# Relative attention: rounds of four batches and steps of 64 queries in place of rounds of two batches and steps of 128

## The edit

A round now holds four batches (64 head rows), a step a quarter of the queries (64) of a round: 4 rounds of 4 steps. One placement matmul has 64 columns, and there are half as many; so with those of the table rows. The key products and the value products have 64 columns in place of 128, and there are twice as many. The queries of a round are no longer held whole: two buffers of 64 queries each form a ring, and each chunk is filled by six reads from device memory, each issued after the one before has landed. The keys of a round are one buffer of twice the size, refilled after the last scores of a round. Two pairs of batches are projected ahead of the first step, the other six inside the first two steps of rounds 0 to 2. Stored queries are laid out by chunk, in pieces of 64. All steps are written out, without a hardware loop. The diff, cut to its core:

```diff
     NS = 2
-    R = B // NS
-    BH = NS * H
+    NP = 2
+    NB = NP * NS
+    R = B // NB
+    BH = NB * H
+    CQ = S // 4
+    STEPS = R * 4
+    PAIRS = B // NS
+    HC = BH // 2
     NJ = 2 * S
     CLIP = (rk_t.shape[1] - 1) // 2
     LEFT = S - 1 - CLIP
...
-        q6, k6 = sb("q6", [PR, BH, S], BF16), sb("k6", [PR, BH, S], BF16)
+        q6, k6 = [sb(f"q6_{n}", [PR, BH, CQ], BF16) for n in range(2)], sb("k6", [PR, BH, S], BF16)
 
         VC = DH + 1
         v_new, v_all = sb("v_new", [P, NT, BH, DH], F32), sb("v_all", [P, NT * BH * VC + 32 - VC], F32)
         v1 = v_all[:, 0:NT * BH * VC].rearrange("p (t h c) -> p t h c", t=NT, c=VC)
-        score = [sb(f"score{t}", [P, NT, BH, P], F32) for t in range(NT)]
-        row_max, shift = sb("row_max", [P, BH], F32), sb("shift", [2 * BH, P], BF16)
-        w2_raw, w2 = sb("w2_raw", [P, BH, 32], F32), sb("w2", [P, BH // 4, P], F32)
-        avT = sb("avT", [P, BH // 4, P], F32)
-        rden, att = sb("rden", [P, BH], F32), sb("att", [P, BH, DH], F32)
+        score = [sb(f"score{t}", [P, NT, HC, 2 * CQ], F32) for t in range(2)]
+        by_query = [a[:].rearrange("p k c (b q) -> p k (c b) q", b=2) for a in score]
+        row_max, shift = sb("row_max", [P, HC], F32), sb("shift", [2 * HC, P], BF16)
+        NG, NQ = BH // 4, CQ // 4
+        w2_raw, w2 = sb("w2_raw", [P, 4, NG, NQ], F32), sb("w2", [P, 4, NG, NQ], F32)
+        avT = sb("avT", [P, NG, CQ], F32)
+        rden, att = sb("rden", [P, HC], F32), sb("att", [P, HC, DH], F32)
         attT = att[:].rearrange("p h d -> p (h d)")
-        x_out = sb("x_out", [P, NS, D], F32)
+        x_out = sb("x_out", [P, NP, D], F32)
...
+        pack_i = pack.rearrange("(i s) n e t -> i (s n e t)", s=NB)
+        half = 3 * NB * D * S
+        query_parts = pack_i[:, 0:half].rearrange("i (c n s e p q) -> i n s e p c q", c=4, n=3, s=NB, e=ND, p=P)
+        query_rows = pack_i[:, 0:half].rearrange("i (c n s e d w) -> i c n d (s e) w", c=4, n=3, s=NB, e=ND, d=DH)
+        key_parts = pack_i[:, half:].rearrange("i (n d s e h t) -> i n d s e h t", n=3, d=DH, s=NB, e=ND, h=HE)
+        key_rows = pack_i[:, half:].rearrange("i (m w) -> i m w", m=3 * DH)
+
+        def pairs_through(h):
+            return NP + sum(1 for g in range(h + 1) if g % 4 < NP and g // 4 + 1 < R)
+
+        def run(step):
+
+            for h in range(-1, STEPS + 1):
+                step(h, front=h + 1 < STEPS, back=0 <= h < STEPS, tail=h >= 1,
+                     project_next=h >= 0 and h % 4 < NP and h // 4 + 1 < R)
...
-            def take_queries(i, first=False):
-
-                sp.wait_ge(packed_out, START + i * 288 + 288)
-                if not first:
-                    sp.wait_ge(scored, START + i * (2 * CH))
+                    sp.wait_ge(done, START + u * 8 + s * 4 + 2 * k + 2)
+                    for e in range(ND):
+                        if k == 0:
+                            sp.dma_start(query_parts[i, n, b, e], q_parts[n][:, e, :].rearrange("p (c q) -> p c q", q=CQ))\
+                                .then_inc(packed_out, 16)
+                        else:
+                            sp.dma_start(key_parts[i, n, :, b, e], k_parts[n][:, e, :]).then_inc(packed_out, 16)
+
+            def take_queries(g):
+
+                sp.wait_ge(packed_out, START + 192 * NB * (g // 4 + 1))
+                if g >= 2:
+                    sp.wait_ge(scored, START + CH * (g - 1))
                 for n, part in enumerate(Q_PARTS):
-                    sp.wait_ge(packed_q[n % 2], START + 48 * i + 16 * (n // 2))
-                    sp.dma_start(heads_of(q6[n * DH:(n + 1) * DH]), rows_of(pack_i[i, part])).then_inc(packed_q[n % 2], 16)
+                    sp.wait_ge(packed_q, START + 96 * g + 16 * n)
+                    sp.dma_start(q6[g % 2][n * DH:(n + 1) * DH].rearrange("d (m h) q -> d m (h q)", h=HE),
+                                 query_rows[g // 4, g % 4, part]).then_inc(packed_q, 16)
 
             def take_keys(i, which):
+                if i:
+                    sp.wait_ge(scored, START + 4 * CH * i)
                 for r in which:
                     n, many = KEY_READS[r]
                     sp.wait_ge(packed_k, START + 16 * NR * i + 16 * r)
-                    first = (3 + K_PARTS[n]) * DH
+                    first = K_PARTS[n] * DH
                     sp.dma_start(k6[n * DH:(n + many) * DH].rearrange("p h t -> p (h t)"),
                                  key_rows[i, first:first + many * DH]).then_inc(packed_k, 16)
...
-            load(0, 1)
-            for s in range(NS):
-                for k in range(2):
-                    pack_parts(0, s, k)
-            take_queries(0, first=True)
+            for u in range(NP):
+                if u:
+                    load(u, 0)
+                load(u, 1)
+                for s in range(NS):
+                    for k in range(2):
+                        pack_parts(u, s, k)
+            take_queries(0)
             take_keys(0, FIRST_KEYS)
             take_keys(0, LAST_KEYS)
-
-            def step(i, t, front=True, back=True, tail=True, project_next=False):
-                h = 2 * i + t
+            take_queries(1)
+
+            def step(h, front, back, tail, project_next):
+                i, t = divmod(h, 4)
+                u = NP * (i + 1) + t
                 if tail:
-                    sp.wait_ge(out_written, START + 16 * (h - 1))
-                    sp.dma_start(x_out[:], res_rows[i - 1 + t, 1 - t]).then_inc(res_loaded, 16)
+                    sp.wait_ge(out_written, START + 32 * (h - 1))
+                    for s in range(NS):
+                        sp.dma_start(halves[s], res_rows[(h - 1) // 4, (h - 1) % 4, s]).then_inc(res_loaded, 16)
+                if back and h + 2 < STEPS:
+                    take_queries(h + 2)
                 if project_next:
-                    load(i + 1, 1)
+                    load(u, 1)
                     for k in range(2):
-                        pack_parts(i + 1, 0, k)
+                        pack_parts(u, 0, k)
                 if tail:
                     sp.wait_ge(out_ready, START + (h - 1) + 1)
-                    sp.dma_start(o_rows[i - 1 + t, 1 - t], x_out[:]).then_inc(out_written, 16)
+                    for s in range(NS):
+                        sp.dma_start(o_rows[(h - 1) // 4, (h - 1) % 4, s], halves[s]).then_inc(out_written, 16)
                 if project_next:
                     for k in range(2):
-                        pack_parts(i + 1, 1, k)
-                    take_queries(i + 1)
+                        pack_parts(u, 1, k)
+                keys_next = back and t == 2 and i + 1 < R
+                if keys_next:
                     take_keys(i + 1, FIRST_KEYS)
                 if back:
 
                     sp.wait_ge(w2_copied, START + 2 * h + 2)
                     for j in range(4):
                         for q in range(4):
-                            sp.dma_start(w2[32 * j:32 * j + DH, :, 32 * q:32 * q + 32],
-                                         w2_raw[32 * q:32 * q + DH, :, :].rearrange("p (g j) q -> p g j q", j=4)[:, :, j, :])\
-                                .then_inc(w2_moved, 16)
-                if project_next:
+                            sp.dma_start(w2[32 * j:32 * j + DH, q], w2_raw[32 * q:32 * q + DH, j]).then_inc(w2_moved, 16)
+                if keys_next:
                     take_keys(i + 1, LAST_KEYS)
 
-            run(sp, step)
-            sp.wait_ge(out_written, START + 16 * NT * R)
+            run(step)
...
-                        for n in range(16):
-                            q = q_first + 16 * (c % 8) + n
-                            j = (c // 8) * P - q + S - 1
-                            ins = pe.matmul(ps_s[c % 2][:].rearrange("p (h q) -> p q h", h=BH)[:, n, :], rk6[:, j:j + P], q6[:, :, q],
+                        for n in range(8):
+                            q = 8 * (c % 8) + n
+                            j = (c // 8) * P - (q_first + q) + S - 1
+                            ins = pe.matmul(ps_s[c % 2][:].rearrange("p (h q) -> p q h", h=BH)[:, n, :], rk6[:, j:j + P], q_now[:, :, q],
...
-                        k, h0 = c // 8, 4 * (c % 8)
-                        if c == 0 and t == 1:
-                            pe.wait_ge(packed_k, START + 16 * NR * (i + 1) + 16 * NR)
+                        k, h0 = c // 8, 8 * (c % 8)
+                        if c == 0 and (h + 1) % 4 == 0:
+                            pe.wait_ge(packed_k, START + 16 * NR * ((h + 1) // 4 + 1))
                         if c < 2:
                             pe.wait_ge(place_copied, START + CH * (h + 1) + 15 + c)
                         else:
                             pe.wait_ge(added, START + CH * (h + 1) + c - 1)
-                        for n in range(4):
-                            ins = pe.matmul(ps_s[c % 2][:, n * P:(n + 1) * P], k6[:, h0 + n, k * P:(k + 1) * P],
```

(113 more changed lines are left out.)

204 lines of the change are left out of this document (93 added, 111 removed).

## What the kernel has to compute

```python
def _L1_xattn_ref(q, k, v, Wq, bq, Wk, bk, Wv, bv, Wo, bo, rk_table, rv_table):
    ...
    qk = jnp.einsum('bhqd,bhkd->bhqk', qh, kh)
    r_k = _rel_emb(rk_table, Sq, Sk)
    q_rk = jnp.einsum('bhqd,qkd->bhqk', qh, r_k)
    attn = jax.nn.softmax((qk + q_rk) / scale, axis=-1)
    w1 = jnp.einsum('bhqk,bhkd->bhqd', attn, vh)
    r_v = _rel_emb(rv_table, Sq, Sk)
    w2 = jnp.einsum('bhqk,qkd->bhqd', attn, r_v)
    out = (w1 + w2).transpose(0, 2, 1, 3).reshape(B, Sq, E)
    return out @ Wo.T + bo
```

## Baseline

| | before |
|---|---|
| time, median of 3 runs | 2757.48 us (2740.9 to 2767.61) |
| the profiled execution | 2750.35 us, span 2748.6 us |
| PE busy | 2021.1 us, 74% of the span |
| DVE busy | 1272.9 us, 46% |
| ACT busy | 836.6 us, 30% |
| L1411 PE placement, 4096 matmuls | 266.2 us busy, mean 237 ns |
| L1488 PE table rows, 8192 records | 180.3 us busy, mean 261 ns |
| L1442 PE keys times queries, 1024 matmuls | 101.9 us busy, mean 237 ns |

### Profiler output for the unedited kernel

The page is one execution under the profiler, slowest core; times in us unless marked ns, Lnnn a source line. Parts: engine busy times, 40 slices in busy tenths (PEclk is TensorE's granted clock), DMA queues, the critical chain, the costliest instruction groups (busy, mean ns, idle before and its releaser), DMA issues. The chain is left out here.

```text
span 2748.6 us, 62616 instructions
## 1 busy us (share of the span) xinstructions
PE 2021.1 (74%) x25379; PEld 1548.4 (56%) x25380; DVE 1272.9 (46%) x2419; ACT 836.6 (30%) x1484; POOL 560.1 (20%) x523
## 2 busy tenths in 40 slices
PE   4777777773776488988888888988837767676773
PEld 3444555442666366777767776767625545454552
DVE  3444444443775165655555555555536652111112
ACT  2233333331221233434343433434205541111110
POOL 1111111110000010101010101111010007888881
PEclk8888899886787667989788979797867768988885
DMA  4455444542121513232232323141012115556556
GB/s 92 81 92 100 85 86 88 93 91 68 46 69 63 136 37 59 56 60 63 48 71 41 79 42 80 39 78 24 18 44 67 61 55 137 116 130 126 131 114 192
DMA packets 253461, 216.84 MB, mean 79 GB/s; under 512 B 70484, under 2 KB 234814, under 8 KB 252336
## 3 DMA queue, kind: packets, MB, share of 16 engines
q1 hardware_dynamic: 219088, 178.48, 28.8%
q0 software_dynamic: 24576, 27.05, 5.8%
q10 hardware_dynamic: 9568, 7.87, 0.9%
HBM read 147.08 MB, written 72.45 MB: 80 GB/s over the span
## 5 line engine op out<-in xcount | busy, mean ns | idle before, releaser
L1411 PE MATMUL r_ps_s<-r_q,r_rk 96*128 96x32 bf16 x4096 | 266.2, 237 | 33.7 <-DMA r_q<-parts_scratch 19.7
L1411 PEld LDWEIGHTS r_ps_s<-r_q,r_rk 96*128 96x128 bf16 x4096 | 248.7, 123 | 59.3 <-issue 51.9
L1488 PE MATMUL r_ps_b<-r_score,r_rv 128*32 128x32 f32 x8192 | 180.3, 261 | 57.7 <-issue 57.7
L1178 DVE TENSOR_TENSOR r_score<-r_score,r_ps_t 128x1024 f32<-128x1024 f32 x128 | 154.6, 1217 | 119.2 <-PE r_ps_t L1422 119.2
L1286 ACT ACTIVATE r_score<-r_ps_s 128x512 f32<-128x512 f32 x256 | 152.9, 597 | 165.2 <-PE r_ps_s L1411 163.0
L1488 PEld LDWEIGHTS r_ps_b<-r_score,r_rv 128*32 128x32 f32 x8192 | 154.6, 136 | 82.3 <-issue 82.1
L1199 DVE TENSOR_TENSOR r_score<-r_ps_s,r_score 128x512 f32<-128x512 f32 x256 | 163.0, 683 | 42.3 <-PE r_ps_s L1442 40.7
L1966 DVE TENSOR_TENSOR e_hT<-e_sil,e_ps_gu 128x256 f32<-128x256 f32 x64 | 27.0, 421 | 320.9 <-ACT e_sil L1988 174.5
L1927 POOL DMA_INDIRECT e_rows<-rows_w_scratch,k_token x128 | 135.4, 1058 | 99.2 <-DVE e_h_last L1954 60.4
L313 DVE TENSOR_REDUCE a_row_max<-a_ps_s 128x2 f32<-128x512 f32 (+1 forms) x192 | 127.3, 685 | 59.8 <-PE a_ps_s L478 55.2
L1995 ACT ACTIVATE e_y<-e_ps_y,e_rows 128x256 f32<-128x256 f32 x128 | 53.7, 471 | 322.0 <-DMA base_scratch<-e_y,k_token 159.0
(11 more groups left out here) (295 smaller groups left out, 4275.1 us busy)
## 6 DMA issues: line engine op xcount, KB each, us to landing
a_q<-parts_scratch SPq DMA_DIRECT2D x96, 128.0 KB, 4.1
a_k<-parts_scratch SPq DMA_DIRECT2D x96, 128.0 KB, 4.2
r_q<-parts_scratch SPq DMA_DIRECT2D x48, 256.0 KB, 5.1
e_wg<-in_L_ffn_expert_wg SPq DMA_DIRECT2D x64, 128.0 KB
e_wu<-in_L_ffn_expert_wu SPq DMA_DIRECT2D x64, 128.0 KB
e_wd<-in_L_ffn_expert_wd SPq DMA_DIRECT2D x64, 128.0 KB
r_k<-parts_scratch SPq DMA_DIRECT2D x8, 768.0 KB, 10.0
rows_w_scratch<-m_row SPq DMA_DIRECT2D x8, 640.0 KB, 3.2
```

Source lines behind the costliest of these rows:

```text
L1178: dve.tensor_tensor(part, part, bcast(ps_t[m % 2][:], NT), ALU.add).then_inc(shifted, 1)
L1411: ins = pe.matmul(ps_s[c % 2][:].rearrange("p (h q) -> p q h", h=BH)[:, n, :], rk6[:, j:j + P], q6[:, :, q], start=True, stop=True)
L1488: ins = pe.matmul(ps_b[n // 16][32 * j:32 * j + 32, :].rearrange("p (h q) -> p q h", h=BH)[:, n % 16, :], rv[:, m * DH:m * DH + 32], score ...
```

## On the chip

Change in run time: -0.55%.

The changed kernel takes 2744.28 us (median of 20 runs, 2732.39 to 2753.19) against 2760.24 us (20 runs) before: ratio 0.9945, 95% interval 0.9929 to 0.9961. So it is 16 us, or 0.55%, faster.

The account below looks back on a forecast made before the run. TensorE was taken to set the pace of the relative attention; -64, -20, +25, +25, -15, +25, +10, +18 and -14 sum to -10 us, giving 2747 us, 8 in 10 between 2695 and 2805.

Parts of the forecast that it names:

- Table rows, -64: Key maxima and table rows: bias-row products halve, VectorE then paces a block at about 1.4 against 1.9 us; 4 us a step.
- Fewer waits for instructions, -14: Whole kernel: fewer waits for instructions save 14 us; no working given.
- Placement, -20: Placement of query-bias scores: matmuls halve at 59 ns each, but ScalarE needs 18 us against some 20 now; saves 20 us.
- the forecast's own rival: Placement bound by strided columns, 1.8 ns each: saves nothing; with key reads bare, 2800 us. Slower by over 1%: 0.30.
- The floor of 18 us: Placement stretch: ScalarE needs 16 x 0.597 + 8 x 1.05 = 18 us, which limits the saving to 20 us.
- Scores at half width, between 0 and 3.8 us a step, +25: Score matmuls, twice as many at half the columns: 3.8 us a step at 59 ns each, nothing if columns set the price.
- A second pair ahead of all steps, +25: Start: two pairs are projected ahead of the first step; one takes 903 to 928, so 25 us more.
- One projecting step less, -15: Steps of the relative attention: one pair less is projected among them, saving 15 us.
- Keys, +25 at the start and +10 at round changes: Reads of a round's keys, twice as large, all three some 36 us: 25 bare at the start, 10 at three round changes.
- Query reads ahead of the load, +18: Six reads of a chunk, one at a time at perhaps 3.5 us, precede the second batch's load: +3 in six steps.

## Afterwards

### Why the total was right and most of its steps weren't

The forecast was 2747 us, a sum of -10, and the kernel took 2744.28 us, 16 less than before. The total held by luck: the misses cancelled.

**Main cause of the measured outcome.** Halving the number of table-row matmuls (64 columns each in place of 32) is what makes the kernel faster. With them cut in halves again and all else as changed, it took 2802.44 us, 1.4% slower than the kernel before, where the changed one is 0.55% faster. Most of that isn't arithmetic: of the 47 us that came back in the stretches of key maxima and table rows, 32 were TensorE idle on issue, 25 of them at the three round changes, when the keys are read. In the idles over 2 us one transfer of the queue for instructions ends 1.2 to 1.7 us before TensorE goes on, so I read the idle as a wait for instructions. The kernel before without its later key reads lost the same idle, 57.7 to 16.7 us, and ran at 0.9847. Of the 92 us that those stretches gained, most was given back: 37 us at the start, 37 in the placement stretches, above all by query reads that stand ahead of a load, and 15 in those of scores and values. With those reads issued behind the load and the stores the time was 2702.56 us, ratio 0.9768; with the six reads in flight together it was 2697.98 us, ratio 0.9751.

**Table rows, -64, taken to be paced by VectorE at 1.4 us a block.** Wrong mechanism. TensorE still paces the block of turned maxima and table rows, at 1.60 us where it was 1.90: 32 records of 64 columns take 1.02 us, not half of 1.31 (distances from the first to the next instruction). That is 0.30 x 8 x 16 = 38 us by this block, and 35 of the 92 us are measured beside the idle. Little of it comes from the halved count: cut in halves again, the block took 1.64 us, so 0.26 of the 0.30 us came with the new layout of scores and outputs. Why stays open.

**Fewer waits for instructions, -14.** Right in sign, given without a working, and four times too small: 54.9 us in the table rows and 14.0 at the loop's back edge became 11.5 and 0, which is 57 us. In the sum with the table rows, 78 were forecast and 92 came.

**Placement, -20, by half the count at 59 ns.** This step failed outright, and the forecast's own rival held: a matmul of 64 columns takes 117 ns, two of 32 took 61 each. The stretch of a step without projections saved 1.1 us. With the moving columns in a row it took 62 ns, so the step between them is half the price. The floor of 18 us that I had ScalarE set was wrong too, since that run has stretches of 14.2 us. I had added up durations, and ScalarE's instructions overlap: its work takes 15.3 us, and the last exponentials run on into the next stretch.

**Scores at half width, between 0 and 3.8 us a step, +25.** 8 matmuls of 64 columns have the length of 4 of 128, about 0.40 us, so they cost nothing more. The second stretches grew by 15 us all the same, and I had no term for it: 16 value products of 64 columns take 0.36 us where 16 of 128 took 0.58, and there are twice as many.

**A second pair ahead of all steps, +25.** It took 33.4 us (961.58 less 928.20), 6.25 of it a wait for its first load, issued behind the first pair's stores in the program's order. **One projecting step less, -15.** There are six and not seven, but it is worth less. Before, the first and second stretch of such a step took 51.9 us with a projection (33.8 and 18.1) and 43.3 without (30.6 and 12.7, in the last round); in the changed kernel's last round they took 40.1 and 41.8. That makes 9 to 12 us, an estimate from these.

**Keys, +25 at the start and +10 at round changes.** The three reads take 14, 7 and 7 us, 28 and not 36. The start waited 12.6 us, and the round changes 0.2 us in all.

**Query reads ahead of the load, +18.** The right mechanism, mis-sized. The six reads take 14.5 us, less than the 21 I had reckoned with, yet putting them elsewhere gave 41 us in the first stretches. The wait on the load is 31 us. Behind it the granted clock falls: 0.98 from 1294 to 1305 us, then TensorE idle for 5.47 us, then 0.50 (the lower level, 1.2 GHz) from 1311.5 to 1317. With the reads behind the load five of the six stretches ran at 0.89 to 0.90, and at 0.72 to 0.83 with them ahead. That fits the other 10 us; it wasn't measured apart.

### What to carry to other kernels

Ask of every wait on an issuing engine what stands behind it in the program's order: six reads waited for in turn cost nothing themselves and 41 us through the load behind them. When matmuls get wider and fewer, price them by a row of the same access pattern; the strided moving operand of the placement paid by the column (1.8 ns each), and almost nothing was won by the halved count. Don't add up durations of instructions that overlap; take the distance between their starts. Look for idle on "issue" beside large transfers: there fewer instructions can be worth more than less arithmetic.

### What I hadn't expected of the hardware

- Idle on issue depends on two things at once: 57.7 us with 512 table-row records a step and all key reads, 16.7 with the same records and no later key reads, 11.5 with 256 records and key reads at three round changes, 48.8 with 512 records and the same three. In each idle over 2 us one 16 KB transfer of the queue for instructions ends, 1.2 to 1.7 us before TensorE goes on.
- bf16 moving columns 128 bytes apart cost 117 ns for 64, and 512 bytes apart 61 ns for 32; in a row 62 ns for 64. With the 128-byte step there, the output's step in PSUM changed nothing.
- A placement matmul's distance hardly follows the clock: 59 ns in the first placement, at a granted clock of 0.50, where four score matmuls after it take 0.58 us, and 57 ns (16 in 0.91) where such four take 0.40.
